# Row maxima and exponent biases of attention scores made per head instead of per pair of heads

**Trace summary.** How to read it: one execution, slowest core, us unless ns; L and a number is a source line. 1 busy time by engine, 2 the same in 40 slices (tenths; PEclk the granted TensorE clock), 3 DMA queues, 4 the chain that set the end, 5 groups by cost and what they waited for, 6 DMA issues and landing times.

```text
span 413.1 us, 9380 instructions
## 1 busy us (share of the span) xinstructions
PE 347.7 (84%) x2498; PEld 194.1 (47%) x2498; DVE 344.9 (83%) x768; ACT 288.2 (70%) x678; POOL 166.5 (40%) x518
## 2 busy tenths in 40 slices
PE   2758785889999989897989897999979899986874
PEld 1442342445555545554545464655545455554532
DVE  5989989998888988898888899889889898876543
ACT  1697797879677867778586868677868676884120
POOL 4511378744343434343344344342434343332311
PEclk9955556568686979698868689686989695969787
DMA  8956575566848674656455656555565655685000
GB/s 255 399 196 107 98 131 80 105 93 135 126 103 134 113 143 104 124 114 130 94 127 108 146 102 142 112 120 114 117 132 119 135 108 115 127 128 103 11 24 25
DMA packets 155735, 50.59 MB, mean 122 GB/s; under 512 B 146429, under 2 KB 153085, under 8 KB 155710
## 3 DMA queue, kind: packets, MB, share of 16 engines
q1 hardware_dynamic: 152990, 43.22, 53.8%
q10 hardware_dynamic: 2720, 7.08, 4.6%
HBM read 12.33 MB, written 2.10 MB: 35 GB/s over the span
## 4 chain that ended last, share of the span: by engine, by line
PE 39%; DVE 19%; issue 14%; ACT 12%; POOL 6%; DMA 4%; SPq 3%; ACTq 2%; DVEq 1%; POOLq 0%
PE ffn L1448 8%; PE scores L1327 7%; ACT probs L536 7%; DVE s_max L845 6%; PE ffn L1406 4%; PE back L1290 4%; PE heads_out L1346 2%; PE back L1296 2%; PE heads_out L1341 2%; PE scores L1406 2%; ACT w_scratch L486 2%; SPq L411 2%; POOL rstd L625 2%; PE front L1303 2%; PE back L1432 2%
## 5 line engine op out<-in xcount | busy, mean ns | idle before, releaser
L536 ACT ACTIVATE probs<-scores,nb,q_scale 128x512 uint8<-128x512 f32 x256 | 197.2, 779 | 50.7 <-POOL nb L659 49.8
L845 DVE TENSOR_REDUCE s_max<-scores 128x2 f32<-128x1024 f32 x128 | 155.6, 1217 | 23.4 <-PE scores L1327 21.1
L1327 PE MATMUL scores<-kT,qT 48*128 48x512 bf16 x256 | 91.0, 477 | 28.6 <-ACT probs L536 24.6
L655 POOL TENSOR_TENSOR nb<-s_max,q_nscale 128x2 f32<-128x2 f32 x128 | 32.7, 256 | 172.4 <-DVE s_max L845 156.1
L1346 PEld LDWEIGHTS heads_out<-V,probsT 128*128 128x128 f16 x1024 | 44.5, 102 | 29.8 <-issue 17.5
L1327 PEld LDWEIGHTS scores<-kT,qT 48*128 48x128 bf16 x256 | 19.4, 96 | 79.8 <-ACT probs L536 60.3
L1406 PE MATMUL ffn<-gu_w,am 128*128 128x512 bf16 x224 | 53.2, 380 | 0.2 <-DVE y L1146 0.2
L536 ACT ACTIVATION_READ_ACCUMULATOR probs<-scores,nb,q_scale 128x1 f32 x256 | 51.5, 201 | 0.0
L1346 PE MATMUL heads_out<-V,probsT 128*128 128x16 f16 x1024 | 47.0, 173 | 1.5 <-DMA probsT<-probs 1.5
L1448 PE MATMUL ffn<-dn_w,hm 128*128 128x256 bf16 x256 | 44.6, 335 | 3.9 <-DVE hm L1109 3.9
L1448 PEld LDWEIGHTS ffn<-dn_w,hm 128*128 128x128 bf16 x256 | 27.5, 117 | 16.3 <-issue 8.3
(11 more groups left out here) (163 smaller groups left out, 502.7 us busy)
## 6 DMA issues: line engine op xcount, KB each, us to landing
w_raw<-in_w_experts ACTq DMA_DIRECT2D x8, 768.0 KB, 9.6
x_ln<-in_x SPq DMA_DIRECT2D x16, 128.0 KB, 2.4
x_res<-in_x SPq DMA_DIRECT2D x16, 128.0 KB, 2.4
probsT<-probs SPq DMA_TRANSPOSE x128, 3.1
out_x<-y SPq DMA_DIRECT2D x16, 128.0 KB, 2.0
ctxT<-in_ctx_t ACTq DMA_DIRECT2D x1, 512.0 KB, 4.5
wkv_sb<-in_wkv SPq DMA_DIRECT2D x1, 512.0 KB, 6.2
bias_row<-in_biases SPq DMA_DIRECT2D x1, 260.0 KB
```

Source lines behind the costliest of these rows:

```text
L536: nc.scalar.activation(low[:, j, :, 0], scores[i][:, j, :], ACT.Exp, bias=nb[:, i, j:j + 1], scale=q_scale[:, parity(t), hd:hd + 1], accum ...
L655: nc.gpsimd.tensor_tensor(nb0[:, i, :], s_max[:, i, :], q_nscale[:, parity(t), 2 * pair:2 * pair + 2], ALU.mult) \
L845: nc.vector.tensor_reduce(s_max[:, pair % 2, :], scores[pair % 2][:, :, :], axis=AX.X, op=ALU.max) \
L1327: last = nc.tensor.matmul(scores[pair % 2][:, j, :], qT[r, parity(t), pair, :], kT[r, pair, :], start=True, stop=True)
```

**Timings so far.**

| what | before |
|---|---|
| median of 3 runs | 415.44 us (413.28 to 418.49) |
| span of the profiled execution (its own time) | 413.1 us |
| PE busy | 347.7 us (84%) |
| DVE busy | 344.9 us (83%), 768 instructions |
| ACT busy | 288.2 us (70%) |
| POOL busy | 166.5 us (40%), 518 instructions |
| chain that ended last, by engine | PE 39%, DVE 19%, issue 14%, ACT 12%, POOL 6% |

**Computes.**

```python
q = _fq_sym(q * scale, axis=-1)          # int8 steps, per token and head
k = _fq_sym(k, axis=-1)
v = _fq_sym(v, axis=2)
attn = jnp.einsum('bhqd,bhkd->bhqk', q, k)
attn = jax.nn.softmax(attn.astype(jnp.float32), axis=-1)
attn = _fq_unsigned(attn, axis=-1)       # 255 levels of the row's largest probability
out = jnp.einsum('bhqk,bhkd->bhqd', attn, v)
x = x + out @ Wp + bp
x = x + ffn(layernorm(x))                # 8 experts, one chosen per token
```

**Modification.** The signals for finished scores, maxima and biases count heads instead of pairs. PE signals after each of the two score matmuls. DVE makes two reductions, each of 128x512 to 128x1, instead of one of 128x1024 to 128x2. POOL makes one instruction per head (multiply, then add a constant) instead of two per pair with a signal between them. It no longer waits for the exponentials of two pairs back, and has one more semaphore increment per head (`carry`). ACT waits for the bias ahead of each head's exponential.

```diff
-        nb0 = sb("nb0", [P, 2, 2], fp32)
...
-        scores_done = signal("scores_done", PAIRS)
-        max_done = signal("max_done", PAIRS)
-        nb0_done = signal("nb0_done", PAIRS)
-        nb_done = signal("nb_done", PAIRS)
+        scores_done = signal("scores_done", HEADS)
+        max_done = signal("max_done", HEADS)
+        nb_done = signal("nb_done", HEADS)
...
-                after(act, nb_done, t, pair + 1)
...
                 for j in range(2):
                     hd = 2 * pair + j
+                    after(act, nb_done, t, hd + 1)
                     nc.scalar.activation(low[:, j, :, 0], scores[i][:, j, :], ACT.Exp,
...
-                after(pool, max_done, t, pair + 1)
                 if pair == 0:
                     after(pool, q_scale_done, t)
-                before, b_pair = unit(t, pair - 2)
-                after(pool, exp_done, before, 2 * b_pair + 2)
-                nc.gpsimd.tensor_tensor(nb0[:, i, :], s_max[:, i, :],
-                                        q_nscale[:, parity(t), 2 * pair:2 * pair + 2], ALU.mult) \
-                    .then_inc(nb0_done.sem, 1)
-                after(pool, nb0_done, t, pair + 1)
-                nc.gpsimd.tensor_tensor(nb[:, i, :], nb0[:, i, :], ln_levels[:, :], ALU.add) \
-                    .then_inc(nb_done.sem, 1)
+                for j in range(2):
+                    hd = 2 * pair + j
+                    after(pool, max_done, t, hd + 1)
+                    carry(pool, "pool")
+                    nc.gpsimd.tensor_scalar(nb[:, i, j:j + 1], s_max[:, i, j:j + 1], q_nscale[:, parity(t), hd:hd + 1],
+                                            math.log(LEVELS), ALU.mult, ALU.add).then_inc(nb_done.sem, 1)
...
-                after(dve, scores_done, t, pair + 1)
-                nc.vector.tensor_reduce(s_max[:, pair % 2, :], scores[pair % 2][:, :, :], axis=AX.X, op=ALU.max) \
-                    .then_inc(max_done.sem, 1)
+                for j in range(2):
+                    after(dve, scores_done, t, 2 * pair + j + 1)
+                    nc.vector.tensor_reduce(s_max[:, pair % 2, j:j + 1], scores[pair % 2][:, j, :], axis=AX.X,
+                                            op=ALU.max).then_inc(max_done.sem, 1)
...
-                    last = nc.tensor.matmul(scores[pair % 2][:, j, :], qT[r, parity(t), pair, :],
-                                            kT[r, pair, :], start=True, stop=True)
-                last.then_inc(scores_done.sem, 1)
+                    nc.tensor.matmul(scores[pair % 2][:, j, :], qT[r, parity(t), pair, :],
+                                     kT[r, pair, :], start=True, stop=True).then_inc(scores_done.sem, 1)
```

More of the change, by code:

```diff
@@ L100, in cross_attention_moe @@
         first_exp = sb("first_exp", [P, 1], fp32)
-        ln_levels = sb("ln_levels", [P, 2], fp32)
         head_scale = sb("head_scale", [P, 2, HEADS], fp32)
@@ L769, in _ @@
             nc.vector.memset(minus_magic[:, :], -MAGIC)
-            nc.vector.memset(ln_levels[:, :], math.log(LEVELS))
             nc.vector.memset(head_scale[:, 0, :], -1.0 / math.sqrt(HD))
```

**Predicted.** It took PE and DVE, both nearly full, as sharing the limit, with waiting in the score loop; +8 us of DVE work and -12 us of PE waiting made about -4 us, 415.4 to 411 us, range 402 to 422.

**Effect.** Run time went up by 0.7%.

The changed kernel takes 418.9 us, the median of 20 runs (414.58 to 420.55); the kernel before took 416.5 us in 20 runs beside it (413.28 to 420.45). The ratio is 1.007, with a 95% interval of 1.0047 to 1.0092: the change makes the kernel slightly slower. The time lies inside the range of the prediction, but the sign is the other one. The mean granted TensorE clock of the 20 executions of the change lies between 0.767 and 0.801, 0.783 on the mean; in 20 executions of the kernel before, measured beside the first experiments, it lies between 0.775 and 0.801, 0.786 on the mean (one more execution, in a slow state at 0.543, took 471.6 us and is left out). In the change 414.6 us go with the highest of its clocks and 420.6 us with the lowest; by the line through these two, an estimate, the 0.003 between the means would be worth about 0.5 us of the 2.4 us.

A forecast was written before the change was run, and what follows sets the result against it.

The forecast's parts named there:

- the sign: Whole kernel: forecast about 4 us faster, 415.4 to 411 us; chance of within 2% 0.53.
- The bound: Loop: PE busy 47.6 and DVE 43.9 of 50 us share the limit, both losing time waiting in the score loop.
- The DVE term: DVE's two reductions per pair: 0.13 us more, 17 us over 128 pairs, half hidden in its wait, +8 us.
- half of PE's 24.6 us of waiting should go, -12 us: PE's wait until the exponentials free a buffer: half of 24.6 us saved, -12 us.
- 0.80 forecast: First bias of a pair: about 0.55 us sooner by the shorter reduction and 0.25 us by the dropped POOL step.
- DVE can also start 0.48 us earlier: DVE's first reduction of a pair: can start after the first score matmul, 0.48 us earlier.
- The dropped POOL step: Two chained POOL instructions (0.26 and 0.24 us) before the exponentials: one dropped, first bias 0.25 us sooner.
- POOL has room: POOL in the score loop: has room for its changed work; no cost in us was given.
- The strongest other side: DVE the true limit with 17 us added, its later results holding PE back: about 426 us; slower by over 2%: 0.17.

The follow-up runs named there:

- the first experiments: Follow-up runs whose exact set the text does not list; the first one told splits only DVE's reduction in the kernel before: 419.9 us, ratio 1.0084.

**Why the prediction was wrong.**

The prediction said 411 us, from 12 us gained and 8 us lost; the kernel went from 416.5 to 418.9 us, ratio 1.007.

**Main cause.** The forecast gain did not come, and a cost was left over. With DVE's cost taken off, the per-head maxima and biases changed the time by nothing that can be measured; what remains is the DVE time that the split adds. The split makes DVE's maxima of a pair of heads cost 1.28 us instead of 1.22 us: two instructions of 681 ns, partly overlapping, against one of 1,217 ns. Over 128 pairs DVE is busy 6.6 us longer (344.9 to 351.5). When the whole change was kept and only the reductions were cut to 480 of 512 keys, so that a pair cost 1.21 us again, the ratio fell from 1.007 to 0.9997 (0.9964 to 1.0030). When only the reduction was split and nothing else was changed, the ratio was 1.0084 (1.0044 to 1.0124). That the sum comes out so is shown by these times. Where in the kernel it arises is not: in the single traces the loop of ten tiles takes 218.3 us before, 221.4 us in the change and 221.7 us in the change over 480 keys, so there the loop is slower with the early maxima whether DVE's cost is on or off.

**The bound: right as far as shown.** PE and DVE were named as the two nearly full engines. DVE is not slack: four comparisons that differ by 1.9 to 8.3 us of DVE work gave 0.3 to 0.5 us of time per us, the two smallest with intervals that reach to about nothing.

**The DVE term: right mechanism, too large.** 17 us of added work and 8 us on the path were forecast, from 0.65 us per reduction and 0.05 us of issue. A reduction measured 0.68 us. For the 0.05 us of issue no row was given, and none shows in the runs: a reduction begins under the tail of the one before it. So the work was 6.6 us, and about 3 us reached the end (1.0070 - 0.9997 of 415 us).

**The step that failed: "half of PE's 24.6 us of waiting should go, -12 us".** PE's wait for the exponentials went from 24.6 to 23.4 us, and to 23.6 us when the DVE price was taken off; with that price off the time was that of before, so the net gain of the per-head maxima and biases was about 0 us instead of 12. The first bias did come sooner, by 0.60 us on the mean (0.80 forecast), but the last bias came 0.03 us later. A pair's second exponential needs that last bias, and PE's second score matmul needs the end of that exponential; it ended only 0.11 us sooner on the mean, most of it in one of the 8 pairs of a tile (pair 5, 0.70 us; pair 3, 0.24 us). Behind pair 5 ACT has to copy the turned queries, and waits there for PE: its wait for biases fell by 11.3 us (49.8 to 38.5), and its waits for PE before two copies rose by 9.5 us (turned queries 12.3 to 18.1, turned attention sums 15.7 to 19.4). With DVE's cost off these two were 21.6 and 18.2 us, and with the single reduction put back 10.2 and 15.9 us. So in these traces they come with the early maxima and not with DVE's time.

**"DVE can also start 0.48 us earlier": wrong.** It starts 0.85 us after the end of the first score matmul, against 0.81 before, since it comes from other work; its wait for scores fell by 5.3 us of 21.1.

**The dropped POOL step: missed a cost.** "POOL has room" is true of its busy share (45%) and says nothing of its latency. The instruction that does both steps takes 264 ns at best (median 265) against a median of 195 ns for one of the two before, and there are two in series. So the dropped step brought 0.06 us instead of the forecast 0.25: the first bias is there 0.72 us after its maximum, against 0.78 before, on the mean. With POOL's part of the change kept and DVE's single reduction put back, the ratio was 1.0093 (1.0056 to 1.0129). At about equal DVE time (344.7 and 343.2 us) the same kernel with early first maxima had 0.9997. Read as a sum, an estimate in which each term has an interval of about 0.4% to either side: POOL, ACT and PE parts +0.9%, earlier first maxima -1.0%, added DVE time +0.7%. By it the earlier maxima are worth about 4 us and the per-head biases cost about as much. POOL's instruction, its added semaphore increment and the finer signals were not tried one by one. Where the +0.9% lands is open: the one trace of that kernel (span 414.3 us) shows no later end of the exponentials.

**The strongest other side** (DVE as the true limit, nothing of the wait returned, 426 us) came nearer in sign: nothing net was returned, and with 3 us of DVE cost instead of its price the time is the measured 419 us. Its way, DVE's later results holding PE back, is not shown by any run.

**How dear lateness is** does not tell what earliness brings. With the bias of before made 0.57 us later per pair the kernel took 433.6 us, ratio 1.0442, at a lower clock (0.727 to 0.748 against 0.775 to 0.801), whose share is not known. The first bias made 0.60 us earlier gave nothing net. That idle time before an engine reads like a price, but it holds only until the next wait takes over.

Not settled is whether DVE's added time costs as throughput or by making the last maximum 0.06 us later. A dose of 4.5 us of DVE work behind the reduction cost 1.0037 (1.0003 to 1.0070), which allows both. Not settled either is how much the start matters: the first score matmul came at 33.0 us in the trace of the change and at 30.3 to 31.7 us in the other kernels compared here, which is as much as the whole effect, and only the medians of many executions stand against it.

**What to carry to other kernels.**

By this case, splitting an instruction so that a consumer can start on the first half pays only if the event that frees the buffer, here the end of the second half, comes sooner. Before crediting it with idle time, follow the last piece through each engine, and look at what the relieved engine waits for next in its own list. On an engine that is 88% busy in the loop, even 60 ns more per pair of heads cost 0.7 to 0.8%. And a stretch of the trace that no changed instruction has reached yet is to be subtracted before two spans are compared: here it was 2.6 of 3.6 us.

**What the hardware showed.**

- Neighbouring DVE instructions overlap, by up to about 80 ns: two reductions of 681 ns took 1.28 us together, and a memset of 59 ns behind a reduction added 1.9 us of busy time in 128 times (15 ns each). A memset of 128x64 (112 ns) added 4.5 us (35 ns each). Sums of durations overstate what small DVE instructions cost.
- A POOL instruction on one or two elements per partition takes 195 ns (median) with two tensors and 265 ns in the multiply-add form with a per-partition scalar; the latter takes 638 ns on average in the 33 cases where it overlaps a DVE multiplication of two SBUF tensors (782 ns at most).
- Executions of one and the same kernel differ in time along with the granted TensorE clock: 414.6 us at 0.801 and 420.6 us at 0.767 in the change.
- The granted TensorE clock was lower, 0.737 in the profiled execution, in the kernel that was slowed by a later bias, with PE busy 364.1 us for the same work that took 347.7 us before; no run separates the clock's share of that kernel's 18 us.
